# The order of two SyncE issues at the end of each batch: a small copy ahead of two wide transfers

### What is the reference?

```python
h = _layernorm(x, g1, b1)
x = _attention(h, h, wq1, wk1, wv1, wo1, bo1) + x          # 16 heads of 64
h = _layernorm(x, g2, b2)
x = _attention(h, cond, wq2, wk2, wv2, wo2, bo2) + x       # cond: (8, 1601, 96)
h = _layernorm(x, g3, b3)
a, gate = jnp.split(h @ w_ff1 + b_ff1, 2, axis=-1)
x = a * jax.nn.gelu(gate, approximate=False) @ w_ff2 + b_ff2 + x
```

### What was edited?

In a batch's eighth pair the issue of the small copy (with its wait for the last high part) stands ahead of `d_rows(..., 2)`, the third group of the differences, instead of behind it. All else keeps its order: group 3 and `kap_rows(after, 1)` follow. In the other pairs `new` is false and the order is the same as before.

```diff
                     if after and pr.g == 0:
                         row(after)
-                    if new:
-                        d_rows(pr.b + 1, 2)
                     k = st.slot(pr.hp, CT - 1)
                     sp.wait_ge(s["exp_done"], (pr.g + 1) * CT)
                     sp.dma_start(p_lo[sh.CLAST:sh.CLAST + LEFT, k, :].bitcast(F32),
                                  p_hi[TWICE:sh.CLAST, k, :].bitcast(F32)).then_inc(s["prow_in"], 16)
                     if new:
+                        d_rows(pr.b + 1, 2)
                         d_rows(pr.b + 1, 3)
                     if after:
                         kap_rows(after, 1)
```

### Where does the old version spend its time?

How to read it: one execution, slowest core, us unless ns; L and a number is a source line. 1 busy time by engine, 2 the same in 40 slices (tenths; PEclk the granted TensorE clock), 3 DMA queues, 4 the chain that set the end, 5 groups by cost and what they waited for, 6 DMA issues and landing times.

```text
span 1772.4 us, 32568 instructions
## 1 busy us (share of the span) xinstructions
PE 1742.3 (98%) x10560; PEld 1504.9 (85%) x10560; DVE 1496.6 (84%) x3007; ACT 1497.6 (84%) x3250; POOL 435.4 (25%) x487
## 2 busy tenths in 40 slices
PE   8999999999999999999999999999999999999999
PEld 7888888878888888888888888888888888888877
DVE  5777777778898989889989889998999899889974
ACT  3688888868898999889988988998999899988893
POOL 0343333321230224023202311241223022301101
PEclk9999999999999999999999999999999999999999
DMA  4100020032335223533443353235323532352320
GB/s 121 13 2 1 3 41 2 2 91 44 55 56 125 52 52 63 117 54 57 89 93 58 55 109 68 52 57 111 77 52 55 128 55 52 53 110 52 55 48 25
DMA packets 147175, 106.46 MB, mean 60 GB/s; under 512 B 102144, under 2 KB 115328, under 8 KB 147008
## 3 DMA queue, kind: packets, MB, share of 16 engines
q1 hardware_dynamic: 146592, 104.24, 30.6%
q10 hardware_dynamic: 416, 0.13, 0.0%
HBM read 11.08 MB, written 1.05 MB: 7 GB/s over the span
## 4 chain that ended last, share of the span: by engine, by line
PE 84%; DVE 7%; DMA 3%; ACT 2%; SPq 2%; issue 1%; ACTq 0%; DVEq 0%
PE bank L1674 19%; PE bank L1700 10%; PE bank L1703 10%; PE bank L1701 10%; PE bank L1636 9%; PE bank L1592 6%; DVE mxp L1206 3%; DVE p_lo L1225 2%; PE bank L1425 2%; PE bank L1615 2%; PE bank L1613 2%; PE bank L1614 2%; PE bank L1632 2%; PE bank L1653 2%; PE bank L1654 2%; PE bank L1655 2%
## 5 line engine op out<-in xcount | busy, mean ns | idle before, releaser
L1225 DVE TENSOR_TENSOR p_lo<-p,p_hi 128x512 fp32r<-128x512 f32 (+1 forms) x960 | 687.4, 717 | 20.4 <-ACT p_hi L923 19.7
L1206 DVE TENSOR_REDUCE mxp<-bank 128x1 f32<-128x400 f32 (+1 forms) x1024 | 558.2, 566 | 67.7 <-PE bank L1636 60.3
L922 ACT ACTIVATE p<-bank 128x512 f32<-128x512 f32 x960 | 587.4, 612 | 17.4 <-PE bank L1674 12.6
L923 ACT ACTIVATE p_hi<-bank 128x512 fp32r<-128x512 f32 x960 | 595.4, 620 | 0.0
L1636 PE MATMUL bank<-ct_hi,q_hi 96*128 96x400 f32 (+1 forms) x1024 | 325.7, 357 | 3.8 <-DVE mxp L1206 2.6
L781 POOL TENSOR_TENSOR o_sum<-o_sb,o_sum 128x256 f32<-128x256 f32 x112 | 89.3, 797 | 934.2 <-ACT o_sb L889 934.2
L1700 PE MATMUL bank<-p_hi,cn_hi 128*97 128x512 f32 x768 | 313.2, 408 | 0.4 <-ACT u_sb L832 0.4
L1703 PE MATMUL bank<-p_lo,cn_hi 128*97 128x512 f32 x768 | 303.4, 395 | 0.2 <-DVE p_lo L1225 0.2
L1701 PE MATMUL bank<-p_hi,cn_lo 128*97 128x512 f32 x768 | 302.5, 394 | 0.0
L1674 PE MATMUL bank<-q_hi,a_both 128*128 128x256 f32 x832 | 234.5, 282 | 3.3 <-DMA x_new<-wt 3.1
L1674 PE MATMUL bank<-q_lo,a_both 128*128 128x256 f32 x832 | 234.5, 282 | 0.0
(11 more groups left out here) (157 smaller groups left out, 2854.4 us busy)
## 6 DMA issues: line engine op xcount, KB each, us to landing
x_new<-wt SPq DMA_DIRECT2D x128, 112.0 KB, 2.3
a_both<-wt SPq DMA_DIRECT2D x128, 112.0 KB, 2.2
x_new<-wt SPq DMA_DIRECT2D x128, 96.0 KB, 2.1
a_both<-wt SPq DMA_DIRECT2D x128, 96.0 KB, 2.1
zn_hi<-zn_hi SPq DMA_DIRECT2D x31, 224.0 KB, 3.9
zn_lo<-zn_lo SPq DMA_DIRECT2D x31, 224.0 KB, 3.9
x_new<-raw SPq DMA_DIRECT2D x16, 384.0 KB, 4.9
a_both<-raw SPq DMA_DIRECT2D x16, 384.0 KB, 4.9
```

The lines of the kernel that those rows point to most:

```text
L922: nc.scalar.activation(p_32[0:kr, k, :], s_ps[bank][0:kr, :], ACT.Exp, scale=SCALE)
L923: nc.scalar.activation(p_hi[0:kr, k, :], s_ps[bank][0:kr, :], ACT.Exp, scale=SCALE).then_inc(s["exp_done"], 1)
L1206: v.tensor_reduce(mxp[:, k, n // 4, n % 4:n % 4 + 1], mx[n % len(mx)][:, 0:MXW[n % 4]], AX.X, ALU.max).then_inc(s["mx_read"], 1)
L1225: v.tensor_tensor(out=p_lo[0:kr, k, :], in0=p_32[0:kr, k, :], in1=p_hi[0:kr, k, :].bitcast(F32), op=ALU.subtract).then_inc(s["plo_done"], 1)
```

### What were the times without the change?

| | |
|---|---|
| median of 3 runs | 1773.62 us (1770.8 to 1775.44) |
| profiled execution | 1774.35 us, span 1772.4 us |
| mean granted TensorE clock | 0.997 |
| TensorE busy | 1742.3 us (98%) |
| VectorE busy | 1496.6 us (84%) |
| ScalarE busy | 1497.6 us (84%) |
| GpSimd busy | 435.4 us (25%) |
| SyncE's queue, share of 16 engines | 30.6% |

### What happened to the run time?

New time over old: 1.004, so close to no change.

The changed kernel took 1777.66 us (median of 7 runs, 1776.08 to 1782.23), the kernel before 1771.55 us (7 runs, 1769.73 to 1775.44): ratio 1.004, 95% interval 1.003 to 1.0051. It is 6.1 us slower, where 10 us less were forecast.

What follows compares the result with a forecast made beforehand. TensorE, busy 98% of the span, was taken as the limit of the second attention. 1773.6 - 11.1 (the copy's wait) = 1762.5 us, with 1 us allowed for give-back: 1763.5 us, range 1760.5 to 1769 us.

Steps and rivals of the forecast that it cites:

- The wait at the copy: Last value product of the eighth pair, seven changes of batch: 11.1 us, about 1.6 us each, all the copy's, would go.
- the 3.5 us that the profile names VectorE for: Same product: 3.5 us named under VectorE's p_lo, claimed to be the copy's, since VectorE's last tile was done at 1056.69 us.
- The price of the delay: Third group and all behind it issued 0.6 to 1 us later, yet there by 1065 us, just in time.
- one deadline behind the copy: Next pair's eighth tile needs third group and K rows' second part at 1067.04 us, or 1.8 us earlier without the wait.
- 1 us for all the rest: Allowance of 1 us on the whole time for VectorE or a later transfer giving a little back.
- strongest way to no gain: Third group late for eighth tile, or maxima's rows delay next pair's seeds: 1.6 us seven times, 1773 to 1776 us.
- The size of the delay: SyncE's issues of the third group and all behind it: some 0.6 to 1 us later.

### Why was the prediction wrong?

**The main cause.** Behind the copy SyncE issues, in program order, the rest of the differences and K rows of the first pair, the maxima's rows of the next pair (four transfers of 0.5 KB with its softmax maxima), their spread over the partitions in two steps, three small end copies, and then the K rows of the second pair. The kernel before issued the two 384 KB transfers of the third group in time in which SyncE otherwise waits for ScalarE's last high part; the changed kernel idles there, 1.5 to 2.8 us at each change of batch, and issues them after the copy. The maxima's rows then start about 1.5 us later at six of the seven changes of batch, counted from the copy, and SyncE is free for the second pair's K rows at 17.0 to 18.5 us behind the copy instead of 15.5 to 16.5. TensorE, no longer held at the eighth pair's last product (those pairs are 1.4 to 2.1 us shorter), comes to the second pair's first scores sooner, 1.7 us at the change near 1055 us, and stands there for the K rows: 13.9 us over the seven changes of batch, where it had stood 11.1 us for the copy before. The kernel with only one of the two transfers behind the copy shows it: the maxima's rows start 5.64 us behind the copy as they did before (5.66), the wait for the K rows is 3.0 us instead of 13.9, and the time is 0.4% under the kernel before (ratio 0.996, interval 0.9945 to 0.9974) and not 0.4% over it. In the kernel before with two transfers of 16 bytes added behind the copy, which delay the maxima's rows as much and move next to nothing, five of the seven first pairs waited for the K rows too, 3.6 us together; its time was not clear of noise from the kernel before (ratio 1.0005, interval 0.9995 to 1.0015), since TensorE was still held at the copy.

**The wait at the copy: right.** The prediction put 11.1 us on the small copy being queued behind the wide transfers, and read the 3.5 us that the profile names VectorE for as the copy's too. All of it went: 0.2 us of waits for the copy are left, and the seven eighth pairs are 12 us shorter (156.7 to 144.7 us). The Trainium skill says (DMA: Bandwidth & Descriptors, "Queues, rings and completion order") that each DMA engine takes the descriptors of its ring in order. The trace agrees: at the change near 1055 us TensorE went on 5.19 us after the copy's issue with both transfers of the group ahead, and 3.34 us after it, without waiting, with both behind. Of this difference 0.8 us is the copy's own issue, 1.45 against 0.66 us. The wait had a third part: at the two changes of batch with the longest waits (2.07 and 1.82 us) SyncE was still issuing the last wide transfer when ScalarE's part was there, and issued the copy 1.1 and 0.5 us after it.

**The price of the delay: the step that failed.** The prediction checked one deadline behind the copy, the eighth tile of the next pair at about 1065 us, and that one held: TensorE does not wait there. It allowed 1 us for all the rest. But SyncE's chain does not end with the group and the K rows of the first pair. It goes on through the maxima's rows, their landing (2.0 us), two spreads and three small copies to the K rows of the second pair. In the kernel before these were issued from 1071.81 us, were there about when TensorE came for them at 1076.29 us (with the 2.4 us of landing that the changed kernel shows, an estimate, at 1076.1), and showed no wait. That looked like slack and was a tie: TensorE came that late because the copy had held it, and the K rows had themselves waited about 1.1 us for ScalarE to copy them out of a bank that TensorE fills. With TensorE's wait gone both the bank and TensorE's need of the rows come sooner; only SyncE doesn't, and the delay (1.0 us at this point) uses up the 1.1 us that it had waited. So the K rows are issued 17.35 us behind the copy as before (17.32), with TensorE ready 1.7 us sooner. The prediction's strongest way to no gain named this path ("the delay runs through the maxima's rows"), with 1.6 us of waiting at each change and 1773 to 1776 us, and it was given 13 chances in 100 together with all else. The waits were 2.0 us in the mean, and the clock's falls came on top.

**The size of the delay: too small.** 0.6 to 1 us was forecast. At the change near 1055 us the issue of the first pair's last K rows ended 1.9 us later by the trace's time (1062.03 instead of 1060.11 us), 1.5 us counted from the copy.

**What was not in the sum: the clock.** Behind four of the seven new waits the granted clock fell to its 1.2 GHz level for some microseconds (0.59 to 0.64 as the mean of 4 us), against two such falls in the kernel before. The four first pairs with a fall took 24.5 us on average and the three without 22.4 us; 0.6 us of this is their longer wait, so that a fall costs about 1.5 us. Two more falls are 3 us, and the waits' difference (13.9 - 11.1) is 2.8 us: together 5.8 us of the 6.1 measured. The same sum, waits at the changes of batch and 1.5 us for each fall there, gives -9.5, +1.9, -1.8 and +6.0 us for the other four kernels (half of the group ahead; two tiny issues added; the end copies moved in the changed kernel; the same in the kernel before), whose eighth and first pairs changed by -9.2, +2.7, -1.1 and +6.0 us against the kernel before. The Trainium skill says (TensorE: Matmul & The Clock Gate, Part 1) that the throttled state is the default and that activity releases it. The trace agrees in so far as in each kernel the falls at the changes of batch stand behind its longest waits there. The length of one wait doesn't settle it: with the two tiny issues added a wait of 1.69 us was followed by a fall, and in the kernel before one of 1.77 us was not.

**What the landing adds.** In the changed kernel with the three end copies moved behind the K rows, the K rows were issued 2.1 us earlier in the mean of the seven changes and TensorE was released only 0.7 us earlier. At the change near 1055 us they landed in 3.3 to 3.9 us instead of 2.3 to 2.5, issued 1 us behind a 224 KB transfer instead of 3.3 us. That kernel took 1768.8 us, as the kernel before (ratio 0.9998). How much of the seven waits is issue time and how much is width on the wire was not parted further. With half of the group ahead, where the head of the chain was on time, most of the wait was gone (3.0 us left of 13.9).

### What carries over to other kernels?

A queue's program order has two costs, and moving one issue trades them: what stands ahead of it delays it, and what is put behind it delays the whole chain that follows. Before an issue is put behind a wait, look at what the queue's engine was doing during that wait: work done there doesn't put back what follows. And when a wait is to be taken from the busiest engine, look at what it meets later at its new pace; a transfer that lands just as it is needed has no slack if the engine was late only because of the wait that goes. Part the work before choosing an end: here one transfer ahead and one behind was 0.4% faster than both ahead, and both behind 0.4% slower.

### What did the runs show of the hardware?

The issue of a small copy on SyncE's queue took 1.45 us with four wide transfers just issued ahead of it (1.0 to 1.5 us over the seven changes of batch) and 0.66 us with two (0.66 to 0.67). The wide transfer that was issued as the fourth in a row took 1.85 us before and 1.43 us after (1.6 to 1.9 and 1.4 to 1.6), where the three ahead of it took 0.6 to 0.8. So with wide transfers just ahead it is not only the landing that comes later, but SyncE's issue itself takes longer. Two extra transfers of 16 bytes, at the change of batch, put back the maxima's rows by 1.0 to 1.6 us, and were themselves issued in 1.75 us together at the change near 1050 us.

What was issued just before counts too: K rows of 112 KB that were issued 1 us behind a 224 KB transfer landed in 3.3 to 3.9 us, and 3.3 us behind it in 2.3 to 2.5.
